# Top-k attention set up in two halves: chunks 2 and 3 worked in pieces inside the attention loop

## The diff under test

The setup of a chunk is cut into 12 pieces, each one product of TensorE with its copy on ScalarE and its end on VectorE. Chunks 0 and 1 are still set up ahead of the loop, now interleaved with the layer norm of the second half and with the picks of tiles 0 and 1. The pieces of chunks 2 and 3 run in the loop, one a slot, in slots 5 to 16 and 30 to 41, each followed by four slots with a half rotation. All rotations are VectorE's. The weights are loaded earlier and merged in the state-space layer. Loads of queries and values and the wait for the stored key table go by chunk. The loop's attention lags its picks by 4 slots in place of 7, and the picks are spread over 115 slots in place of 118. SBUF is laid out anew: index queries in a ring of two chunks, one set of rotation tables, one softplus buffer, the row turns in one PSUM bank in place of two, bank 5 and bank 3 for the pieces. One table set with both exp and log is loaded ahead.

The core of the diff:

```diff
-        ATTN_LAG = NG - 1
-        PICK_SLOTS = NG * NT - 10
+        ATTN_LAG = 4
+        PICK_SLOTS = NG * NT - 13
         SLOTS = NG * NT + ATTN_LAG + 4
+
+        PIECES = ("ik", "iq0", "iq1", "iq2", "iq3", "cq", "raw", "qp0", "qp1", "rows", "ql0", "ql1")
+        NPIECE = len(PIECES)
+        PIECE_SLOT = {2: 5, 3: 30}
+
+        def piece_bank(c, k):
+
+            return bank[(NPIECE * c + k) % 4] if c < FRONT else bank[(3, 5)[k % 2]]
+
+        def pieces_at(s):
+
+            return [(c, s - s0) for c, s0 in PIECE_SLOT.items() if 0 <= s - s0 < NPIECE]
+
+        def piece_ends_at(s):
+
+            return pieces_at(s - 1)
+
+        def turns_at(s):
+
+            return [(c, s - s0 - NPIECE) for c, s0 in PIECE_SLOT.items() if 0 <= s - s0 - NPIECE < 4]
...
+        q_split = [place(f"index_q{h}", early_offset + 4 * (T + h * RING), [RING], F32R) for h in range(NIH)]
...
+            for s in range(SLOTS):
+                for c, k in pieces_at(s - 1):
+                    if PIECES[k] == "rows":
+                        store_rows(c)
+                    elif PIECES[k] == "ql1":
+                        store_latents(c)
+                    elif PIECES[k] == "qp0" and c + 1 < NCH:
+                        load_key_rope(c + 1)
+                for c, half in turns_at(s - 1):
+                    if half % 2 == 1:
+                        store_queries(c, half // 2)
+                    if half == 3 and c + 1 < NCH:
+                        load_tables(c + 1)
...
-            pool.wait_ge(x_ready, 4 * L_TOPK + 4)
-            for c in range(NCH):
-                pool.wait_ge(t_mu, c + 2)
-                pool.wait_ge(t_tab[c], 80)
-                pool.wait_ge(t_store_g, STORES_Q * (c + 1))
-                cos, sin = rope_tab[c][:, 2, :], rope_tab[c][:, 3, :]
-                for b, (f0, f1, op) in enumerate(((cos, sin, ALU.subtract), (sin, cos, ALU.add))):
-                    steps.did(pool.tensor_tensor(rot_tg[:, 0, :], mu[c % 2][:, 0, :], f0, ALU.mult))
-                    steps.did(pool.tensor_tensor(rot_tg[:, 1, :], mu[c % 2][:, 1, :], f1, ALU.mult))
-                    last = pool.tensor_tensor(rot[:, 2 + b, :], rot_tg[:, 0, :], rot_tg[:, 1, :], op)
-                    if b == 0:
-                        steps.did(last)
-                last.then_inc(t_rotg, 1)
-                pool.wait_ge(t_rotg, c + 2)
-                if c == EARLY:
-                    pool.wait_ge(t_store_k, STORES_K * (EARLY + 1))
-                    pool.wait_ge(t_rot, EARLY + 1)
-                    gather(0)
-            pool.wait_ge(t_rot, EARLY + 2)
-            gather(1)
-            pool.wait_ge(t_store_k, STORES_K * (NCH + 1))
-            for i in range(EARLY, NT):
+            for i in range(NT):
+                if i % 4 == 0:
+                    pool.wait_ge(t_store_k, STORES_K * (i * P // C + 1))
                 gather(i)
...
+                elif name[:2] == "iq":
+                    h = int(name[2])
+                    last = mm(o_, Wiq[:, h * P:(h + 1) * P], tokens)
+                elif name == "cq":
+                    last = mm(o_[0:DCQ, :], Wdq[:], tokens)
+                elif name == "raw":
+                    last = mm(o_[0:ROW, :], Wkeys[:], tokens)
+                elif name[:2] == "qp":
+                    pe.wait_ge(t_cqs, c + 1)
+                    last = mm(o_, (Wqr1, Wqr2)[int(name[2])][:], cq)
+                elif name[:2] == "ql":
+                    h = int(name[2])
+                    last = mm(o_, Mq[:, h * P:(h + 1) * P], cq)
...
+            def topk_front():
+
+                pe.wait_ge(s_tk, N_TK)
+                pe.wait_ge(x_ready, 4 * L_TOPK + 4)
+                ln_center(L_TOPK, 1)
+                for k in range(4):
+                    piece(0, k)
+                ln_mean(L_TOPK, 1)
+                for k in range(4, 7):
+                    piece(0, k)
+                ln_spread(L_TOPK, 1)
+                pe.wait_ge(ln_applied, LN0 + 4 * L_TOPK + 4)
+                sums(0)
+                for k in range(7, 10):
+                    piece(0, k)
+                index_turn(0)
+                sums(1)
+                for k in range(10, NPIECE):
+                    piece(0, k)
+                for k in range(5):
+                    piece(1, k)
...
                     for i, what, k in SLOT_STEPS[s]:
                         if what == "sum":
                             index_scores(i, k)
+                    for c, k in pieces_at(s):
+                        piece(c, k)
                     if 0 <= n - 1 < GROUPS:
                         probs_turn(n - 1)
...
+            def topk_front():
+
+                ln_square(L_TOPK, 1)
+                for k in range(4):
+                    piece(0, k)
+                ln_sqrt(L_TOPK, 1)
+                act.preload_act_table_set("natural_log_exp_and_others")
+                for k in range(4, 7):
+                    whole_piece(0, k)
+                sums(0)
+                for k in range(7, 10):
+                    whole_piece(0, k)
+                sums(1)
+                for k in range(10, NPIECE):
+                    whole_piece(0, k)
+                for k in range(NPIECE):
+                    whole_piece(1, k)
...
                             index_relu(i, k)
+                    for c, k in pieces_at(s):
+                        piece(c, k)
                     if 0 <= n - 1 < GROUPS:
                         probs_copy(n - 1)
+                    for c, k in pieces_at(s):
+                        piece_exp(c, k)
                     if 0 <= n < GROUPS:
                         probs(n)
+                    for c, k in pieces_at(s):
+                        piece_log(c, k)
+                act.wait_ge(t_store_l, STORES_L * NCH)
+                steps.leave(steps.k, 1)
...
+            def keys_rotate(c):
+
+                at_ = slice(c * C, (c + 1) * C)
+                dve.wait_ge(t_rawd, c + 1)
+                dve.wait_ge(t_krope[c], 16)
+                v.tensor_tensor(KL[0:2 * DR, at_], raw[0:2 * DR, :], key_rope, ALU.mult).then_inc(t_kl, 1)
+
+            def queries_rotate(c, half):
+
+                which, b = divmod(half, 2)
+                cos, sin = rope_tab[:, 2 * which, :], rope_tab[:, 2 * which + 1, :]
+                f0, f1, op = ((cos, sin, ALU.subtract), (sin, cos, ALU.add))[b]
+                if half == 0:
+                    dve.wait_ge(t_mu, 2 * c + 2)
+                    dve.wait_ge(t_tab[c], 64)
+                if c == 0 and half == 0:
+                    dve.wait_ge(ln_inv, 4 * L_TOPK + 4)
+                if c >= 1 and b == 0:
+                    dve.wait_ge((t_store_q, t_store_g)[which], STORES_Q * c)
+                v.tensor_tensor(rot_tmp[:, 0, :], mu[:, 0, :], f0, ALU.mult)
+                steps.did(v.tensor_tensor(rot_tmp[:, 1, :], mu[:, 1, :], f1, ALU.mult))
+                v.tensor_tensor(rot[:, half, :], rot_tmp[:, 0, :], rot_tmp[:, 1, :], op).then_inc(t_rot, 1)
+                dve.wait_ge(t_rot, 4 * c + half + 1)
+
+            def topk_front():
+
                 dve.wait_ge(s_tk, N_TK)
-
-                def front(c):
-                    at_, raw_, mu_ = slice(c * C, (c + 1) * C), raw[c % 2], mu[c % 2]
-                    dve.wait_ge(t_ln, 2 * c + 1)
-                    if c >= 2:
-                        dve.wait_ge(t_rows, c - 1)
-                        dve.wait_ge(t_rotg, c)
-                    v.scalar_tensor_tensor(raw_[0:2 * DR, :], bank[1][0:2 * DR, :], 0.0, k_abs, ALU.max, ALU.add)
-                    v.tensor_copy(raw_[2 * DR:ROW, :], bank[1][2 * DR:ROW, :]).then_inc(t_rawd, 1)
-                    dve.wait_ge(t_ln, 2 * c + 2)
-                    v.scalar_tensor_tensor(mu_[:, 0, :], bank[5], 0.0, q_abs[:, 0, :], ALU.max, ALU.add)
-                    v.scalar_tensor_tensor(mu_[:, 1, :], bank[6], 0.0, q_abs[:, 1, :], ALU.max, ALU.add)\
-                        .then_inc(t_mu, 1)
-                    dve.wait_ge(t_mu, c + 2)
-                    dve.wait_ge(t_rawd, c + 1)
-                    dve.wait_ge(t_tab[c], 80)
-                    v.tensor_tensor(KL[0:2 * DR, at_], raw_[0:2 * DR, :], key_rope[:, at_], ALU.mult)
-                    v.tensor_copy(KL[2 * DR:ROW, at_], raw_[2 * DR:ROW, :])
-
-                def index_rest(c, h):
-
-                    dve.wait_ge(t_iqh, 5 * c + h + 1)
-                    at_ = slice(c * C, (c + 1) * C)
-                    part_, hi, lo = (slice(64, P), q_split[h], q_split[h]) if h < NIH else (slice(0, P), k_hi, k_lo)
-                    v.tensor_tensor(lo[part_, at_], bank[INDEX_BANKS[h]][part_, :], hi[part_, at_], ALU.subtract)\
-                        .then_inc(t_iqs, 1)
-
-                def rotate(c):
-
-                    at_, mu_ = slice(c * C, (c + 1) * C), mu[c % 2]
-                    dve.wait_ge(t_store_q, STORES_Q * (c + 1))
-                    cos, sin = rope_tab[c][:, 0, :], rope_tab[c][:, 1, :]
```

(228 more changed lines are left out.)

321 lines of the change are left out of this document (144 added, 177 removed).

## The program it belongs to

```python
def _forward(x, W_dkv, W_uk, W_uv, W_dq, W_uq, W_qr, W_kr, W_out, idx_wq, idx_wk, idx_w, raw_delta):
    c_kv = x @ W_dkv
    q_i = (x @ idx_wq).reshape(B_, L_, N_IDX_HEAD, D_HEAD)
    k_i = x @ idx_wk
    s_i = jax.nn.relu(jnp.einsum('bthd,bsd->bths', q_i, k_i))
    I = jnp.einsum('bths,h->bts', s_i, idx_w)
    I = jnp.where(local[None], jnp.inf, I)      # the last 64 keys always
    I = jnp.where(causal[None], -jnp.inf, I)
    _, idx = jax.lax.top_k(I, kk)               # 96 keys of each query
    key_c = (c_kv @ W_uk)[bi, idx].reshape(B_, L_, kk, N_HEAD, D_HEAD)
    value = (c_kv @ W_uv)[bi, idx].reshape(B_, L_, kk, N_HEAD, D_HEAD)
    c_q = x @ W_dq
    query_c = (c_q @ W_uq).reshape(B_, L_, N_HEAD, D_HEAD)
    query_r = _pope((c_q @ W_qr).reshape(B_, L_, N_HEAD, D_ROPE), angles_q[None, :, None, :])
    kr_sel = (x @ W_kr)[bi, idx]
    key_r = _pope(kr_sel, angles_k[None, None, :, :])   # angle by the rank of the key
    scores = (jnp.einsum('bhld,bhlkd->bhlk', q_c, k_c) + jnp.einsum('bhld,blkd->bhlk', q_r, key_r)) * scale
    attn = jax.nn.softmax(scores.astype(jnp.float32), axis=-1).astype(v.dtype)
    out = jnp.einsum('bhlk,bhlkd->bhld', attn, v)
    return out.transpose(0, 2, 1, 3).reshape(B_, L_, N_HEAD * D_HEAD) @ W_out

def _pope(x, angles):
    cos, sin = (jnp.cos(angles), jnp.sin(angles))
    mu1, mu2 = jnp.split(jax.nn.softplus(x), 2, axis=-1)
    return jnp.concatenate([mu1 * cos - mu2 * sin, mu1 * sin + mu2 * cos], axis=-1)
```

## Baseline

| what | value |
|---|---|
| time, median of 3 runs (lowest, highest) | 1364.27 us (1357.66, 1373.55) |
| span of the profiled execution | 1540.3 us |
| mean granted TensorE clock in it | 0.743 of full speed |
| busy: PE, DVE, ACT, POOL | 1138.3, 835.0, 737.4, 532.3 us |
| gathers of GpSimd (L545) | 496, 990 ns each |
| instructions | 20077 |

### Its profile

The page is one execution under the profiler, slowest core; times in us unless marked ns, Lnnn a source line. Parts: engine busy times, 40 slices in busy tenths (PEclk is TensorE's granted clock), DMA queues, the critical chain, the costliest instruction groups (busy, mean ns, idle before and its releaser), DMA issues. The chain is left out here.

```text
span 1540.3 us, 20077 instructions
## 1 busy us (share of the span) xinstructions
PE 1138.3 (74%) x6808; PEld 807.1 (52%) x6808; DVE 835.0 (54%) x1764; ACT 737.4 (48%) x1795; POOL 532.3 (35%) x532
## 2 busy tenths in 40 slices
PE   6499989979996782777677866777667636388996
PEld 2288756726671221555555645565555525375554
DVE  3477555345534564765565565665666635125436
ACT  3822367718755441554444444454545524265325
POOL 2000000000002386466666666666766463400000
PEclk7699899959985665766666677666767756577889
DMA  5000000000022143133223221322212222100000
GB/s 187 1 1 1 1 1 0 1 0 1 0 74 91 64 126 71 43 56 54 51 39 55 55 58 33 57 55 55 56 35 57 44 52 48 27 15 14 1 1 28
DMA packets 74488, 61.99 MB, mean 40 GB/s; under 512 B 31570, under 2 KB 59028, under 8 KB 73876
## 3 DMA queue, kind: packets, MB, share of 16 engines
q1 hardware_dynamic: 58516, 36.31, 9.7%
q0 software_dynamic: 15872, 24.41, 7.6%
HBM read 52.53 MB, written 8.13 MB: 39 GB/s over the span
## 5 line engine op out<-in xcount | busy, mean ns | idle before, releaser
L545 POOL DMA_INDIRECT arena_lo<-key_table,idx_T x496 | 490.9, 990 | 302.0 <-issue 133.9
L579 PE MATMUL bank<-arena_lo 128*32 128x32 f32 (+6 forms) x1656 | 209.8, 276 | 112.1 <-issue 55.0
L579 PEld LDWEIGHTS bank<-arena_lo 128*32 128x32 f32 (+5 forms) x1656 | 178.0, 166 | 165.7 <-issue 128.6
L558 POOL TENSOR_TENSOR arena_lo<-arena_lo 128x512 f32<-128x512 f32 x8 | 11.8, 1474 | 474.2 <-DVE arena_lo L1656 473.9
L1303 ACT ACTIVATE arena_hi<-bank 96x512 f32<-96x512 f32 x128 | 74.7, 584 | 120.3 <-remote 71.7
L1329 ACT ACTIVATE arena_hi<-bank 32x128 f32<-32x128 f32 x128 | 33.6, 262 | 200.3 <-remote 166.3
L891 PE MATMUL bank<-ident,arena_hi 128*96 128x128 f32 x512 | 111.2, 359 | 22.8 <-DVE arena_hi L1748 22.8
L1716 DVE SCALAR_TENSOR_TENSOR arena_lo<-arena_lo,iw 128x512 f32<-128x512 f32 (+4 forms) x114 | 76.0, 667 | 84.5 <-ACT arena_lo L1286 54.3
L579 PE MATMUL bank<-index_k_hi,index_q 128*128 128x512 f32 (+5 forms) x160 | 92.0, 576 | 21.0 <-ACT arena_lo L1286 11.4
L1286 ACT ACTIVATE arena_lo<-bank 128x512 f32<-128x512 f32 (+4 forms) x152 | 76.0, 510 | 56.3 <-remote 26.6
L911 PE MATMUL bank<-ident,arena_hi 128*128 128x128 f32 x128 | 48.8, 381 | 65.9 <-ACT arena_hi L1314 50.5
(11 more groups left out here) (257 smaller groups left out, 2463.0 us busy)
## 6 DMA issues: line engine op xcount, KB each, us to landing
arena_lo<-key_table,idx_T POOLq DMA_INDIRECT x496
arena_lo<-q_l SPq DMA_DIRECT2D x64, 64.0 KB
arena_lo<-q_lat SPq DMA_DIRECT2D x32, 128.0 KB
arena_lo<-q_g SPq DMA_DIRECT2D x64, 64.0 KB
h<-in_h SPq DMA_DIRECT2D x2, 1024.0 KB, 7.8
q_l<-arena_hi SPq DMA_DIRECT2D x8, 256.0 KB
q_g<-arena_hi SPq DMA_DIRECT2D x8, 256.0 KB
q_lat<-arena_hi SPq DMA_DIRECT2D x8, 256.0 KB
```

The lines of the kernel that those rows point to most:

```text
L545: pool.indirect_dma_start(out=G[b][:, q, :], out_offset=None, in_=key_table[0:index_width(i), :], in_offset=bass.IndirectOffsetOnAxis(ap=i ...
L579: return pe.matmul(out_, lhsT, rhs, start=start, stop=stop, **kw)
```

## Expected

It took a serial setup with no full engine, then a loop paced by in-order TensorE, ScalarE and VectorE. Setup saves 65 us plus a few, the loop gives back about 40: net 30 us, 1335 us, range 1290 to 1375.

## Timing with the edit

Change in run time: -4.7%.

| | before | after |
|---|---|---|
| time, median of 4 runs each | 1361.02 us | 1295.49 us (1291.67 to 1298.31) |
| ratio, 95% interval | | 0.953 (0.9493 to 0.9566): faster |
| span of the profiled execution | 1540.3 us; a second one 1360.8 us | 1296.5 us |
| first gather issued | 541.8 us (second profile) | 475.6 us |
| last gather issued | 1191.5 us | 1120.3 us |

The first profiled execution of the kernel before was an unusually long one. Where rows of the first profile are meant, the text says so; everything else compares with the second. Some runs of a kernel are over 1.5% longer than its fastest one (one of the kernel before beside the experiments, two of the last experiment), and differences are read from the others.

A forecast was written before the change was run, and what follows sets the result against it.

The forecast's parts named there:

- the idle shares of the engines in the loop: Attention loop: TensorE, ScalarE and VectorE work in order and feed each other, so their idle time won't hide moved work.
- 40 us are given back: Attention loop: 24 pieces at 1.3 us and 8 rotation halves at 1.2 us cost about 40 us.
- The setup was expected to save 65 us: Serial setup ahead of the loop: its end near 530 us, against 593 and 614 us before, saves 65 us.
- a few more for the lag: Attention loop: three slots less lag save a few us beyond the setup's 65 us.
- GpSimd can gather tile 0 after the first chunk: Setup: gathers of tile 0 can go once the first chunk is set up; no size given.
- 18 us of VectorE: Setup: an initial VectorE wait of 18 us, within the 165 us from residual to first rotated group.
- pace of about 6 us a slot: Attention loop behind the setup: it runs about 6 us a slot.
- The strongest way to the other side: Loop gives back some 85 us through longer handovers and table reloads, initial wait stays: 1385 us; slower by over 1%: 0.15.

The follow-up runs named there:

- the last experiment: Kernel after, with VectorE held before slot 0 of the loop until the last gather of tile 1 has landed; 1320.33 us, median of all four runs.

## Review

### Why the prediction was wrong

The prediction had the side right (faster), the size wrong: 1335 us, range 1290 to 1375, against 1295.5 us, which is inside the range. It forecast 29 us less and there were 65.5.

Two profiles of the kernel before are spoken of: the first, which the prediction had, spans 1540.3 us, and the second, of the unchanged kernel, 1360.8 us. Where nothing else is said, its waits and moments are those of the second. The view of the gathers in the first:

```profile
L545 POOL DMA_INDIRECT arena_lo<-key_table,idx_T x496: 942/947/1475, 539.1 to 1334.8; - x166
its engine sat idle before it (us, times) until:
  issue: 133.9, 435
  remote: 71.2, 41
  PE bank L579: 59.1, 16
```

The main cause of the gain is that the chain of indirect gathers on GpSimd starts 66.2 us earlier (475.6 in place of 541.8 us), as it waits for the stored key rows of one chunk and no longer for those of two and for its own rotations of three. That chain is the limit of the attention layer before and after the change: 496 gathers at 1.30 us, first to last 649.7 us before and 644.7 us after, with 6.5 and 4.8 us of waits for TensorE in it (and 8.4 us of rotations before the change), and the layer ends 18 us behind the last gather in both. With the gathers alone held 53 us and the setup left as short as the change makes it, the kernel took 1337.8 us, 42 us more. With every fourth gather left out it took 1233.6 us, 62 us less.

Point by point:

- That the idle shares of the engines in the loop hide nothing of the moved work, so that 40 us are given back: this failed, and it is the step that made the size wrong. The prediction read TensorE at 71, VectorE at 59, ScalarE at 48 and GpSimd at 66 of 100 us, took none of them for the limit, and so charged the 24 setup pieces and 8 rotation halves moved into the loop with 40 us, at 1.3 and 1.2 us each, which are guesses below the 2 and 2.1 us that it had read for one. The chain of gathers, which sets the loop's end, took none of that: it waits 4.8 us for TensorE in place of 6.5. The moved work went into waits of the other engines. VectorE's part of it is 42 operations with 29 us of busy time in the loop, and its waits for gathered rows fell from 122.6 to 80.6 us.
- What hid GpSimd as the limit was the gap of 0.30 us behind each gather, put down as "issue". With it, the 68 gathers in 100 us of the first profile already fill 87 us, and the 76 to 79 gathers of every such stretch from 600 to 1000 us in the second fill 98 to 100. The timeline of GpSimd shows it in a few lines, gathers with nothing but that gap between them. The Trainium skill says in "Perfetto Trace Analysis", What "DMA-bound" means, that an issuing engine whose track is solid with DMA slices is itself the bound, as those slices are the making of descriptors and not the movement of data. The trace agrees, but for the gaps of 0.30 us, which leave the track at 76%: from the first gather to the last the gathers' packets take 18% of the 16 DMA engines' time in the kernel after (19% before), while GpSimd goes from one gather to the next.
- The setup was expected to save 65 us and a few more for the lag. From the residual (451.8 us before, 451.7 after) to the first rotation of gathered rows it went from 145.3 to 66.5 us, 79 us less, counted from the second profile. This term was undersized, by 14 us, and it isn't what the time follows: the gathers' start is, which moved by 66.2 us. That 65 lies so near to 66.2 is luck, as it was worked out for another stretch. The gathers' start had been named in half a sentence ("GpSimd can gather tile 0 after the first chunk") and given no price.
- The prediction rested on a profiled execution of 1540.3 us beside timed runs of 1361 us. In it the gathers took 796 us from first to last, and GpSimd had 71.2 us of waits for events from outside. The long waits at 593 and 1305 us in that trace are not in the second profile. The prediction left the first of them, 18 us of VectorE, out of the 65 us of saving, and let it stand in the case in which the time is 1385 us. Its pace of about 6 us a slot was that execution's, too: in the second the rotations of the 128 groups follow one another by 4.7 us. A span 13% over the timed runs was a reason to trust counts and single durations from that trace (0.94 us a gather) and no wait.
- The strongest way to the other side, in which each piece lengthens its slot by its full cost, tables are reloaded and the time is 1385 us, did not happen. In the kernel after, the exp and log of the pieces in the loop run without a table load.

Is it the earlier gathers alone, then? No. With the gathers early and the loop started 27.5 us later against them, about what one more chunk set up ahead of it would do, the chain grew from 644.7 to 670.0 us, with one wait of 24.1 us for the first values product. From the residual to its last output tile the layer took 710.1 in place of 686.9 us, 23 more; the kernel's two shorter runs took 1306.9 and 1314.1 us, 11 and 19 more than with the change alone. The gathers may be two tiles ahead and no more, 48 gathers or 62 us, so the early start is used only as the loop follows soon behind it, and the moving of chunks 2 and 3 is what lets it. The room beside the gathers is limited too: with the moved projections, copies and rotations done twice, GpSimd waited 36.0 us for TensorE and the kernel took 1323.0 us, 27.5 us more.

Not tried: all rotations on VectorE without the rest of the change, the merge in the state-space layer alone, the lag of 4 slots alone. The 8.4 us of GpSimd rotations between two tiles' gathers are read from the trace. What made the first profiled execution of the kernel before so long stays open.

### What to carry to other kernels

Before charging moved work to a loop, find the engine that does not wait there. Divide the stretch by the number of the engine's instructions in it, and compare with the duration of one plus the fixed gap behind it. An engine at 76% busy can be full. If a chain of that kind sets the end, ask of a change first when the chain starts, how long it is, and whether its buffers let it run. Work on other engines costs nothing until it delays the release of those buffers, and then the time grows by what the chain waits: here the chain became 27.1 us longer and the time 27.5 us. And when the profiled span is far from the timed one, profile again before reading waits.

### What the runs showed of the hardware

An indirect gather of 128 rows of 384 bytes took GpSimd 0.94 to 0.95 us in the median, 0.98 to 0.99 in the mean, with 0.30 us before the next, and this was the same in every kernel run here, whatever the other engines did. The mean was 994 ns in the kernel after and 978 where the gathers began 53 us later; in the other profiles it was 986 to 991.

The median time from issue to landing was 3.4 us in the profile of the kernel after and 2.5 us in the second one of the kernel before and in all four experiments. Two of these began their gathers even earlier than the kernel after, at 467.6 and 467.9 us, so the early start alone does not explain the 3.4 us, and what does stays open. The kernel after, and the one with the moved work done twice:

```profile
DMA to landing us min/median/max: 2.4/3.4/5.5
...
DMA to landing us min/median/max: 2.4/2.5/4.9
```

The Trainium skill says in "Perfetto Trace Analysis", DMA Instruction — SWDGE (GPSIMD), that the end which the profile gives such an instruction is that of descriptor making, not of the movement; the trace agrees, with 0.94 us shown for the instruction and 2.4 us as the least time to landing.
